# Prototype attention in one block with Wv after the weighting, and later picks of twelve query heads

## What was changed

The tokens of the context come from DRAM a second time, untransposed and with room for a column of ones, by one more transfer in load_pair. The prototype stage is one block: the weighting is done on these tokens themselves, and Wv is applied once to the turned means of each batch. The query and its product with Wk are made by batch; the maxima are split by batch, the first batch's amid the second's products. The loop handles groups of four tiles, two to a bank of PSUM, with four banks, one row product for two tiles and one exponential for two tiles. In cross attentions project_heads picks heads 0 to 3 alone; heads 4 to 15 are picked by the attention itself between its first products, and ScalarE copies them.

```diff
--- before.py
+++ after.py
-    probs0 = [part(PAIR * CTX_TILES * (D + 1) + TOK * i, [TOK]) for i in range(3)]
+    probs0 = [part(PAIR * CTX_TILES * (D + 1) + 2 * TOK * i, [2 * TOK]) for i in range(4)]
...
+                sp.dma_start(v0.rearrange("p t d -> p (t d)"),
+                             tokens_in[bass.ds(pair, 1), :, :].rearrange("a p n -> (a p) n")).then_inc(tokens_loaded, 16)
...
-        picks = [(q_stack, q_parts, q_jobs, h) for h in range(HEADS)]
+        picks = [(q_stack, q_parts, q_jobs, h) for h in range(HEADS if tokens_only else GROUP)]
...
+        picked_after = {c: GROUP + i for i, c in enumerate(c for c in range(chunks) if c % 4 < 3)} if cross else {}
...
+                        if 1 <= u < GROUPS:
+                            pe.wait_ge(picks_copied, GROUP * u)
...
+                def pick(h):
+                    i = h - GROUP
+                    if i >= 2:
+                        pe.wait_ge(picks_copied, i - 1)
+                    for j in range(3):
+                        mm = pe.matmul(ps[PART_ROWS * j:PART_ROWS * (j + 1), 4 + i % 2, :], select[:, h, :],
+                                       q_parts[:, j, :], start=True, stop=True)
+                    mm.then_inc(picked, 1)
                 for c in range(lead):
                     phase_a(c)
+                    if c in picked_after:
+                        pick(picked_after[c])
                     if c >= chunks and c % chunks == min(1, chunks - 1):
                         turn_maxima(c // chunks - 1)
+                if picked_after:
+                    pe.wait_ge(picks_copied, len(picked_after))
...
+                for i in range(len(picked_after)):
+                    act.wait_ge(picked, i + 1)
+                    act.copy(q_stack[0:SCORE_ROWS, GROUP + i, :], ps[0:SCORE_ROWS, 4 + i % 2, :]).then_inc(picks_copied, 1)
...
                 for c in range(lead):
                     phase_a(c)
+                    if c % 2 == 0 and c // 2 < HEADS - GROUP:
+                        pick(GROUP + c // 2)
                     if c >= quarters and c % quarters == 6:
                         turn_bounds(c // quarters - 1)
+                pe.wait_ge(picks_copied, HEADS - GROUP)
...
-    def project_prototypes():
-    ...
+    def prototype_attention():
...
+        pairs = PAIR * tiles // 2
+        groups = [range(2 * g, min(2 * g + 2, pairs)) for g in range(-(-pairs // 2))]
+        seam = tiles // 2
...
+                def queries():
+                    for b in range(PAIR):
+                        pe.matmul(ps[:, 4 + b, 0:TOK], w("0q"), normed[:, cols[b]], start=True, stop=True) \
+                            .then_inc(q_ready, 1)
+                    for b in range(PAIR):
+                        pe.wait_ge(q_copied, b + 1)
+                        pe.matmul(ps[:, 6 + b, 0:TOK], w("0kT"), tmp_a[:, cols[b]], start=True, stop=True) \
+                            .then_inc(qk_ready, 1)
+                def phase_a(n):
+                    b, r = n // 4, n % 4
+                    qt, half = r // 2, r % 2
+                    bank = 2 * (n % 2)
+                    if r == 0:
+                        pe.wait_ge(qk_copied, b + 1)
+                    if n >= 2:
+                        pe.wait_ge(max_done, n - 1)
+                    for col in range(0, HALF - half, 512):
+                        width = min(512, HALF - half - col)
+                        mm = pe.matmul(ps[:, bank + col // 512, 0:width],
+                                       tmp_b[:, b * TOK + qt * P:b * TOK + (qt + 1) * P],
+                                       ctx[:, b, half * HALF + col:half * HALF + col + width], start=True, stop=True)
+                    mm.then_inc(a_ready, 1)
+                def turn_maxima(b):
+                    pe.wait_ge(neg_ready, b + 1)
+                    for i in range(2):
+                        mm = pe.transpose(ps[0:3, 4 + 2 * b, i * P // 2:(i + 1) * P // 2].bitcast(BF16),
+                                          parts[:, 2 * b + i, :], ident16[:, :])
+                    mm.then_inc(neg_turned, 1)
+                def scores_t(group):
+                    for p in group:
+                        if p < 4:
+                            pe.wait_ge(max_done, 7 + p // 2)
+                        else:
+                            pe.wait_ge(exp_done, p - 3)
+                        if p == 0 or p == seam:
+                            pe.wait_ge(row_ready, 1 + p // seam)
+                        if p == seam:
+                            row = neg_row0[:, :].rearrange("p (b n) -> p b n", b=PAIR)
+                        else:
+                            row = neg_row0[:, cols[int(p > seam)]].unsqueeze(1).to_broadcast([3, 2, TOK])
+                        pe.matmul(ps[:, p % 4, :], ones16[:, :], row, start=True, stop=False, skip_group_check=True)
+                    for p in group:
+                        for n in (2 * p, 2 * p + 1):
+                            b, t = n // tiles, n % tiles
+                            mm = pe.matmul(scores_of(n), ctx[:, b, t * P:t * P + tile_rows(t)], tmp_b[:, cols[b]],
+                                           start=False, stop=n % 2 == 1, skip_group_check=True)
+                        mm.then_inc(st_ready, 1)
+                def weighted(group):
+                    for p in group:
+                        pe.wait_ge(exp_done, p + 1)
+                        for n in (2 * p, 2 * p + 1):
+                            b, t = n // tiles, n % tiles
+                            e = probs_of(n)
+                            for qt in range(2):
+                                mm = pe.matmul(ps[:, 4 + 2 * b + qt, 0:D + 1], e[:, qt * P:(qt + 1) * P],
+                                               v0[0:tile_rows(t), n, :], start=(t == 0), stop=(t == tiles - 1))
+                        mm.then_inc(pv_done, 1)
+                def turn_means(b):
+                    pe.wait_ge(normalised, 2 * (b + 1))
+                    for qt in range(2):
+                        mm = pe.transpose(ps[:, 4 + 2 * b, qt * P:(qt + 1) * P], attn_tok[:, b, qt, :], ident[:, :])
+                    mm.then_inc(o_turned, 1)
+                def values_of_means(b):
+                    pe.wait_ge(o_copied, b + 1)
+                    pe.matmul(ps[:, 5 + 2 * b, 0:TOK], w("0v"), tmp_a[:, cols[b]], start=True, stop=True).then_inc(mixed, 1)
                 pe.wait_ge(weights_loaded, 16)
+                queries()
                 pe.wait_ge(ctx_loaded, 16)
...
+                for n in range(4 * PAIR):
+                    phase_a(n)
+                    if n == 5:
+                        turn_maxima(0)
+                pe.wait_ge(ones_set, 1)
+                for g in range(len(groups) + 1):
+                    if g < len(groups):
+                        scores_t(groups[g])
+                    if g == 1:
+                        turn_maxima(1)
+                    if g == seam // 2 + 2:
+                        turn_means(0)
+                    if g >= 1:
+                        weighted(groups[g - 1])
+                    if g == seam // 2 + 3:
+                        values_of_means(0)
+                turn_means(1)
+                values_of_means(1)
...
+                def split_maxima(b):
+                    two, k = slice(2 * b, 2 * b + 2), 4 * b
+                    m, rest, part_ = max8[:, two], neg_f[:, two], parts[:, two, :]
+                    dve.wait_ge(max_done, 4 * (b + 1))
...
+                dve.wait_ge(tokens_loaded, 16)
+                dve.memset(v0[:, :, D:D + 1], 1.0).then_inc(ones_set, 1)
+                for n in range(4 * PAIR):
+                    largest(n)
+                    if n == 3:
+                        split_maxima(0)
+                    if n == 5:
+                        row_of_maxima(0)
+                split_maxima(1)
+                row_of_maxima(1)
...
+                def exponential(p):
+                    act.wait_ge(st_ready, p + 1)
+                    if p >= 4:
+                        act.wait_ge(pv_done, p - 3)
+                    if tile_rows((2 * p) % tiles) == tile_rows((2 * p + 1) % tiles):
+                        e = act.activation(probs0[p % 4], ps[:, p % 4, :], ACT.Exp, scale=scale0)
+                    else:
+                        for n in (2 * p, 2 * p + 1):
+                            e = act.activation(probs_of(n), scores_of(n), ACT.Exp, scale=scale0)
+                    e.then_inc(exp_done, 1)
...
+    tokens = np.zeros((BATCHES, CTX_TILES * P, D + 1), np.float32)
+    tokens[:, 0:CTX, 0:D] = g["ctx_1024"]
+    tokens = tokens.reshape(pairs, PAIR * CTX_TILES, P, D + 1).transpose(0, 2, 1, 3).reshape(pairs, P, -1)
```

More of the change, by code:

```diff
@@ L117, in take, with build_program @@
         return got[0] if n == 1 else got
-def build_program(nc, x_in, ctx_in, cond_in, weights_in, modw_in, bias_in, const_in, rope_in, out, last_stage=99):
+def build_program(nc, x_in, ctx_in, cond_in, weights_in, modw_in, bias_in, const_in, rope_in, tokens_in, out, last_stage=99):
```

(124 more changed lines are left out.)

## The program it belongs to

```python
# layer 0
nx = _layer_norm(x, ln_gamma, ln_beta)
q = nx @ Wq
k = prototype_bank @ Wk          # prototype_bank is ctx_1024
v = prototype_bank @ Wv
scores = jnp.einsum('bth,bph->btp', q, k) * H ** (-0.5)
weights = jax.nn.softmax(scores, axis=-1)
evidence = jnp.einsum('btp,bph->bth', weights, v)
# ... router and three experts on [nx, evidence, anchor], gated
# layers 1 and 2: x = x + self attention; x = x + cross attention to ctx_1024; x = x + feed-forward
# layer 3: windowed self attention; cross attention over the 16 largest scores; gated feed-forward
```

## The kernel as it stood

| | before |
|---|---|
| median of three runs | 2396.84 us |
| profiled execution, its own time | 2405.59 us |
| its span in the trace | 2403.6 us |
| TensorE matmul busy | 2033.8 us (85%) |
| VectorE busy | 1576.3 us (66%) |
| ScalarE busy | 1309.9 us (54%) |
| mean granted TensorE clock | 0.865 |

### One profiled run, no edit

The page is one execution under the profiler, slowest core; times in us unless marked ns, Lnnn a source line. Parts: engine busy times, 40 slices in busy tenths (PEclk is TensorE's granted clock), DMA queues, the critical chain, the costliest instruction groups (busy, mean ns, idle before and its releaser), DMA issues. The chain is left out here.

```text
span 2403.6 us, 40177 instructions
## 1 busy us (share of the span) xinstructions
PE 2033.8 (85%) x14750; PEld 939.8 (39%) x14750; DVE 1576.3 (66%) x4767; ACT 1309.9 (54%) x2668; POOL 137.1 (6%) x131
## 2 busy tenths in 40 slices
PE   7987999787998867889778879987889988688887
PEld 5533344443444422333344424443434434233333
DVE  5255875466772569999533658845577715799995
ACT  1334477442775535888413436763537655268784
POOL 1003000031000100000000120000300002000000
PEclk9878899896998767999879879997979988679888
DMA  3001220002210020110010031100022000101100
GB/s 155 1 1 29 51 48 2 28 17 47 39 26 1 7 42 6 27 32 17 2 38 0 1 60 33 35 2 28 17 47 48 17 1 18 31 17 22 27 17 6
DMA packets 14333, 62.68 MB, mean 26 GB/s; under 512 B 5665, under 2 KB 5793, under 8 KB 11041
## 3 DMA queue, kind: packets, MB, share of 16 engines
q1 hardware_dynamic: 14112, 59.86, 11.8%
HBM read 14.47 MB, written 0.52 MB: 6 GB/s over the span
## 5 line engine op out<-in xcount | busy, mean ns | idle before, releaser
L1001 DVE TENSOR_REDUCE maxima<-ps 128x1 f32<-128x801 f32 (+3 forms) x656 | 583.3, 920 | 145.7 <-PE ps L854 98.8
L1133 ACT ACTIVATE shared<-ps 128x512 f32<-128x512 f32 (+1 forms) x960 | 521.3, 597 | 214.9 <-PE ps L901 212.9
L1359 DVE MAX8 ctx<-ps 128x8 f32<-128x100 f32 (+1 forms) x2048 | 379.6, 250 | 27.2 <-PE ps L1254 26.5
L1487 ACT ACTIVATE shared<-ps 128x512 f32<-128x512 f32 (+1 forms) x416 | 247.3, 601 | 67.4 <-PE ps L1290 50.3
L920 PE MATMUL ps<-shared,values 128*32 128x256 f32 (+1 forms) x3328 | 269.4, 396 | 0.0
L1254 PE MATMUL ps<-k_room,q_stack 96*128 96x400 bf16 (+1 forms) x512 | 181.9, 381 | 80.3 <-DVE ctx L1359 78.2
L901 PE MATMUL ps<-q_stack,k_room 99*128 99x256 bf16 (+1 forms) x1504 | 241.6, 284 | 1.9 <-ACT shared L1133 1.3
L854 PE MATMUL ps<-k_room,q_stack 96*128 96x512 bf16 (+2 forms) x768 | 214.1, 372 | 21.9 <-DVE maxima L1001 13.4
L1474 ACT ACTIVATE shared<-ps 128x512 bf16<-128x512 f32 (+1 forms) x344 | 206.0, 599 | 35.2 <-PE ps L1281 34.8
L901 PEld LDWEIGHTS ps<-q_stack,k_room 99*128 99x128 bf16 (+1 forms) x1504 | 115.1, 101 | 181.2 <-ACT shared L1133 110.7
L1281 PE MATMUL ps<-q_stack,k_room 99*128 99x256 bf16 (+1 forms) x832 | 172.2, 293 | 7.3 <-DVE shared L1436 6.9
(11 more groups left out here) (253 smaller groups left out, 2694.5 us busy)
## 6 DMA issues: line engine op xcount, KB each, us to landing
k_room<-k_room SPq DMA_DIRECT2D x80, 300.2 KB
k_room<-k_parts SPq DMA_DIRECT2D x120, 100.1 KB
weights<-in_weights SPq DMA_DIRECT2D x1, 5187.0 KB, 17.4
shared<-shared SPq DMA_DIRECT2D x16, 300.2 KB
ctx<-in_ctx SPq DMA_DIRECT2D x2, 1601.0 KB, 6.9
shared<-in_rope SPq DMA_DIRECT2D x2, 1601.0 KB, 6.6
q_stack<-neg_rows SPq DMA_DIRECT2D x192, 3.0 KB
shared<-k_parts SPq DMA_DIRECT2D x24, 100.1 KB
```

Source lines behind the costliest of these rows:

```text
L1001: dve.tensor_reduce(dst, src, AX.X, ALU.max).then_inc(max_done, 1)
L1133: e = act.activation(probs[n % 4][0:rows, 2 * hp:2 * hp + 2, :], src, ACT.Exp, scale=SCALE)
L1359: m = dve.max(candidates[:, u % 2, r, at:at + 8], ps[:, n % 3, k:QUARTERS[quarter][1]:pieces])
L1487: act.activation(probs[n % 4][0:rows, 2 * hp:2 * hp + 2, :], src, ACT.Exp, scale=SCALE) \
```

## A guess before measuring

The prediction took TensorE to bound the kernel where the prototype stage runs. It summed 34 us from that stage plus 25 from project_heads less 6 for returned picks to 53 us, giving 2344 us, range 2328 to 2360.

## Timing with the edit

Faster: a run takes 1.6% less time than it did.

| | before | after |
|---|---|---|
| median, same chip | 2396.98 us (2396.52 to 2402.35, 4 runs) | 2359.77 us (2356.83 to 2360.67, 4 runs) |
| profiled execution, its own time | 2405.59 us | 2360.67 us |
| its span in the trace | 2403.6 us | 2359.0 us |
| mean granted TensorE clock | 0.865 | 0.860 |

The ratio is 0.9838, 95% interval 0.9821 to 0.9855: 37.2 us, or 1.6%, faster by the medians. The two profiled executions differ by 45 us, as that of before lay 8.6 us over its median; sums over the traces have to be read with that in mind.

What follows compares the result with a forecast made beforehand.

Steps and rivals of the forecast that it cites:

- the price of the picks: Four long softmax attentions: twelve picks return to TensorE, 0.4 us each; 1.5 us allowed per attention, 6 us lost in all.
- The term of 34 us: Prototype stage: 49 us for 66, so 17 us saved in each of two pairs, 34 in all.
- the part ahead of the maxima: Prototype stage's start: only two small products and their copies stay, 3.5 us for 11.4, values loaded meanwhile.
- Maxima and row: Prototype stage, 14.0 us before: maxima stay at 11 us, the splitting before the loop goes under TensorE's work.
- The loop with its tail: Prototype stage, 40.6 us before: 4.8 us a group, 31 us for 6.5 groups, plus 3.5 us of tail holding Wv.
- The term of project_heads: Ahead of six attentions: picking four heads instead of sixteen takes 3 us for 7.2, saving 4.2 each, 25 us.
- the strongest way to be wrong: Four attentions: picks and idle gaps hold the clock at 1.2 GHz, 15 us lost in each, ending near 2404 us.
- the two terms of the forecast: Moved picks: 25 us saved in project_heads less 6 us returned in the four long softmax attentions.
- the wait that went under other work: Prototype stage, between maxima and loop: the splitting (2.5 us) goes under TensorE's work, leaving 11 us of 14.0.

## Looking back

### Why the prediction was right in direction and too large

The forecast was 2344 us, within 2328 to 2360, from three terms: 34 us off the prototype stage, 25 us off project_heads, and 6 us back for the picks among the attentions' first products. The time was 2359.77 us, 37.2 us faster instead of 53. It lies 0.23 us inside the slow end of the range, with two of the four runs beyond it; that it lies inside at all is luck. Two of the three terms were right; the third, the price of the picks, was too small.

- **The main cause is the prototype stage.** With it changed alone the kernel took 2370.84 us against 2402.66, 31.8 us less (24 to 40). The term of 34 us was right: the stage went from 66.0 to 48.3 us and from 64.3 to 48.0.
- **Its parts were read well, with two misses that cancel.** Leaving out 26 projections with Wv took the part ahead of the maxima from 11.4 to 3.55 us (forecast 3.5); the load that replaces them ended 5 us before it could hold up the first maximum. Maxima and row went from 14.0 to 12.5 us where 11 was forecast: the products of the first piece (801 columns) were done 2.6 us after their start, the next ones 1.35 apart. The loop with its tail went from 40.6 to 32.2 us where 34.5 was forecast.
- **Two things made the loop shorter.** Before, its first 10 us ran at half the clock behind a wait for the row of maxima (granted clock 0.55 from 57 to 68 us, then 1.00; a tile took 2.33 us, then 1.28); now the loop starts without that wait and has the clock at 1.00 throughout. At 1.28 us a tile the loop of before would have taken 33.3 us without its tail instead of 38.2, so that start cost about 4.9 us; that the wait is what brought the clock down was not tried by itself. The changed loop takes 28.8 us, another 4.5 less, and its tail, which now holds Wv, 1.0 us more. With groups of two tiles instead of four the stage was 0.9 and 1.5 us longer: the size of the group is the smaller part of that 4.5.
- **The term of project_heads was right:** 4.0 to 4.4 us in each of six places, 25.4 in all.
- **The step that failed is the price of the picks in the long attentions.** The forecast saw that a pick of 0.4 us does not fit into TensorE's 0.2 us of idle at the half clock, expected the clock to rise under the added work, and allowed 1.5 us for each of the four. In fact the clock stood at 0.50 (1.2 GHz) for 20 us, a chunk (the products for one maximum) with a pick took 1.33 us where before a chunk took 0.96, and the first scores came 24.3 us after the start instead of 20.4: 3.95 us lost in each of four places, 15.8 for the 6 forecast. That is nearly all of what project_heads had gained ahead of these attentions (16.6 us). The forecast had named this as the strongest way to be wrong, picks that hold the clock at 1.2 GHz, and priced it at 15 us in each attention; it happened, at 3.95.
- **Most of it is the clock, not the picks' work.** With every pick of these attentions issued twice, the kernel took 2354.16 us in one run, the clock of the first one rose to 0.97 after 5 us, a chunk with a double pick took 0.99 us, and the first scores of the four came after 21.3 to 22.5 us, with as many copies and maxima: 0.9 to 2.1 us of the 3.95 were left. What keeps the clock down with single picks stays open. The half clock was there ahead of the attention too: its four picks and first products run at 0.50 from the start, while before, the block of sixteen picks came out of project_heads with the clock raised (0.59 in the first 20 us).
- **Where the picks did pay** is the cross attention of layer 3 (top attention), for which the forecast had no loss: project_heads gives 4.4 us there and the attention loses 0.6 and 1.3, as VectorE, busy 19.43 of the first 20 us there, sets the pace with TensorE at the half clock as well. With the picks moved alone the kernel took 2392.53 us against 2402.66, 10.1 us less (6 to 16), half of the 19 that the two terms of the forecast make.

With the measured price the sum is 34 + 25 - 16 - 2 = 41 us. The two halves of the change, each alone, gave 31.8 and 10.1 us, 41.9 together. The other 4 us to the measured 37.2 are not tied to a stage. They are of the size by which untouched code differs within one run: the second long attention of before took 184.8 us in the first pair and 189.2 in the second.

The Trainium skill, "TensorE: Matmul & The Clock Gate", Part 1, says that the half rate is the default and that activity releases it. The run with double picks agrees (0.50, then 0.97). The changed kernel does not fit as long as activity is read from the busy rows: 19.59 of 20 us busy in the first long attention, and 0.50 all the time.

The Trainium skill, "TensorEngine Tiling (Array Packing)", Key Properties, says that a change of the tiling mode drains TensorE. The prices of a pick at half the clock fit with that: 0.43 us each in a row (four picks, 12 products, from 215.05 us), but 0.66 between the attention's own products (1.33 us for a chunk with a pick, less an estimated 0.67 for a chunk of 801 columns at 1.2 GHz). That the drain is what costs the 0.23 us was not tried by itself.

### What to carry to other kernels

Work moved into another engine's slack is free only if the receiving engine has slack at the clock that it has there: read the granted clock of that very stretch, and price the move at it. A product that disappears by algebra (a projection applied to means instead of to every row) gave here what the rows said, 7.8 us where 7.9 was forecast; the wait that went under other work gave half of its forecast, 1.5 us of 3. Where TensorE ran at half its clock, a few more products shortened the stretch here; a stretch that records as full does not mean that the clock is up.

### What the runs showed of the hardware

Doubling TensorE's picks made four stretches 1.9 to 3.1 us shorter each (first scores after 22.5, 21.4, 21.6 and 21.3 us for 24.3): the granted clock over these stretches was 0.80 in the first and 0.90 in the other three, instead of 0.50. With single picks TensorE had no recorded idle but for 0.41 us at the end of the first 20 us of the first long attention (19.55 to 19.59 us busy in all four), and the clock still stood at 0.50 for these 20 us, in all four long attentions, and again in all four with the picks moved alone.
